# Making the rotation's coefficients from a sorted Delta t, in groups, in a four-layer conditioned residual stack

**Profile.** The page is one execution under the profiler, slowest core; times in us unless marked ns, Lnnn a source line. Parts: engine busy times, 40 slices in busy tenths (PEclk is TensorE's granted clock), DMA queues, the critical chain, the costliest instruction groups (busy, mean ns, idle before and its releaser), DMA issues.

```text
span 1142.7 us, 28433 instructions
## 1 busy us (share of the span) xinstructions
PE 1107.7 (97%) x6076; PEld 929.1 (81%) x6076; DVE 911.9 (80%) x1353; ACT 779.2 (68%) x1824; POOL 675.6 (59%) x819
## 2 busy tenths in 40 slices
PE   7599999999999999999999999999999999999996
PEld 5488888888788888888888888887888888787884
DVE  7488787778987787777978877878877878888876
ACT  4376776767676776767767667767767767676764
POOL 7445556557656556556657556566565566575563
PEclk9799999999999999999999999999999999999999
DMA  8889879998998988899889889988988989798981
GB/s 287 345 275 315 315 279 343 317 310 279 381 337 289 319 326 304 294 330 332 330 306 360 299 291 338 313 300 314 350 306 286 351 310 344 267 378 314 325 290 64
DMA packets 97708, 354.58 MB, mean 310 GB/s; under 512 B 11890, under 2 KB 12022, under 8 KB 80084
## 3 DMA queue, kind: packets, MB, share of 16 engines
q1 hardware_dynamic: 96196, 351.58, 86.6%
q10 hardware_dynamic: 1296, 0.80, 0.2%
HBM read 317.99 MB, written 34.34 MB: 308 GB/s over the span
## 4 chain that ended last, share of the span: by engine, by line
PE 90%; DMA 3%; DVE 2%; issue 2%; ACT 1%; SPq 1%; DVEq 0%; POOL 0%; ACTq 0%; POOLq 0%
PE ps_mix L1115 10%; PE ps_l L1142 10%; PE ps_l L1104 10%; PE ps_l L1088 10%; PE ps_l L1132 10%; PE ps_l L1136 10%; PE ps_hT L1162 9%; PE ps_l L1099 5%; PE ps_l L1092 5%; PE ps_x3T L1152 5%; PE ps_y L1185 2%; PE ps_y L1183 2%; PE ps_y L1182 2%; DMA wup_sb<-Wup 1%; DVE w_lo L901 1%
## 5 line engine op out<-in xcount | busy, mean ns | idle before, releaser
L642 ACT ACTIVATE w_hi<-w_in 128x1024 fp32r<-128x1024 f32 x256 | 270.8, 1058 | 213.5 <-POOL w_in L496 213.5
L901 DVE TENSOR_TENSOR w_lo<-w_in,w_hi 128x1024 fp32r<-128x1024 f32 x256 | 334.7, 1307 | 28.4 <-ACT w_hi L642 27.9
L509 POOL TENSOR_SCALAR var_eps<-square_sum 128x1 f32<-128x1 f32 x128 | 24.4, 190 | 418.6 <-DVE w_lo L901 309.0
L930 DVE TENSOR_TENSOR x<-ps_l,rows 128x512 f32<-128x512 f32 x126 | 87.1, 691 | 119.8 <-PE ps_l L1142 119.6
L688 ACT ACTIVATE x3T<-ps_x3T,minus_bup 128x128 f32<-128x128 f32 x512 | 145.6, 366 | 43.4 <-PE ps_x3T L1152 40.2
L503 POOL TENSOR_TENSOR x_lo<-x_in,x_hi 128x512 fp32r<-128x512 f32 x127 | 164.0, 1291 | 15.0 <-ACT x_hi L618 15.0
L528 POOL TENSOR_TENSOR x_beta<-x,rows 128x512 f32<-128x512 f32 x128 | 169.7, 1326 | 0.0
L496 POOL TENSOR_TENSOR w_in<-w_in,ident 128x512 f32<-128x512 f32 x128 | 164.8, 1288 | 0.0
L1115 PEld LDWEIGHTS ps_mix<-mix,x 128*128 128x128 f32 x1024 | 125.2, 192 | 31.7 <-issue 31.5
L1088 PE MATMUL ps_l<-w_hi,x_hi 128*128 128x512 f32 x512 | 150.4, 416 | 0.0
L1142 PE MATMUL ps_l<-w_lo,x2T_hi 128*128 128x512 f32 x512 | 138.9, 391 | 5.9 <-DVE w_lo L901 5.9
(11 more groups left out here) (158 smaller groups left out, 1846.2 us busy)
## 6 DMA issues: line engine op xcount, KB each, us to landing
w_in<-W SPq DMA_DIRECT2D x128, 1024.0 KB, 6.6
rows<-sample_rows SPq DMA_DIRECT2D x128, 768.0 KB, 7.2
x_in<-xT SPq DMA_DIRECT2D x128, 256.0 KB, 6.1
w_in<-W SPq DMA_DIRECT2D x128, 256.0 KB, 5.1
out<-yb SPq DMA_DIRECT2D x128, 256.0 KB, 6.7
w_in<-W0T SPq DMA_DIRECT2D x7, 1024.0 KB, 5.7
wup_sb<-Wup SPq DMA_DIRECT2D x1, 2560.0 KB, 13.6
w_in<-W0T SPq DMA_DIRECT2D x4, 512.0 KB, 5.9
```

What stands on the lines that cost most here:

```text
L642: act.activation(w2_hi[:, halves[n]], w2_in[s % WB][:, halves[n]], ACT.Copy).then_inc(w2_hi_made, 1)
L901: dve.tensor_tensor(w2_lo[:, half], w2_in[s % WB][:, half], w2_hi[:, half].bitcast(fp32), ALU.subtract).then_inc(w2_lo_made, 1)
```

**Starting point.**

- median of 3 runs: 1145.02 us (1144.66 to 1147.13)
- profiled execution: 1144.5 us, span 1142.7 us
- TensorE (PE) busy: 1107.7 us, 97%
- VectorE (DVE), ScalarE (ACT), GpSimd (POOL) busy: 80%, 68%, 59%
- chain that ended last: PE 90%, DMA 3%, DVE 2%, issue 2%
- DMA: 354.58 MB, mean 310 GB/s
- PE busy in 40 to 45, 45 to 50, 50 to 55, 55 to 60 us: 2.77, 2.20, 0.02, 5.00 us
- granted TensorE clock in these: 0.66, 0.50, 0.50, 0.64 (1.00 before and after)
- DMA share in these: 1.07, 0.96, 1.01, 0.78

**Computes.**

```python
x = x + x @ W0[subject].T + b0[subject]
a, ang = amplitudes ** delta_t, frequencies * delta_t      # per pair of tokens and sample
c, s = a * cos(ang), a * sin(ang)
x = x + stack(c * x_even - s * x_odd, s * x_even + c * x_odd)   # tokens in pairs
x = x + x @ W2[category] + b2[category]
u = x + relu(x @ W1[language] + b1[language]) @ Wup[language] + bup[language]
x = x + layernorm(u) * gamma[language] + beta[language]
```

**Change tried.**

- Delta t is sorted: TensorE multiplies `dt_col`, broadcast over the tokens, with the one-hot matrix, which gives Delta t of every turn on every partition. The loads of amplitudes and frequencies as rows, their spreading by TensorE and the copy go.
- Angles are made by token and turn, 256 columns wide instead of 128, and their sines go straight into `sin1` and `cos1`. The sorting matmuls, the products on VectorE and two copies go.
- Powers are made by GpSimd, for 24 turns before the turns begin (turns 2 to 25, in parts of 8 and 16 columns), and in 13 groups of 8 columns (6 in the last), one at the end of each of turns 1 to 13. GpSimd multiplies them in, with three operations per group.
- Wup's five parts are rounded in turns 3 to 7 instead of 1 to 5, and their rests made in turns 4 to 8 instead of 2 to 6. `RAW` is 7 instead of 5 with five buffers, so blocks 5 and 6 reuse buffers 0 and 1.
- The load of rows for turns 2 and 3 waits for the sines instead of the coefficients.

```diff
-    RAW = 5
+    RAW, RAWB = 7, 5
+    FIRST_ROUNDED = 3
+    COEF_FIRST, COEF_TURN = 24, 8
+    coef_groups = [slice(2, 2 + COEF_FIRST)] + \
+        [slice(n, min(n + COEF_TURN, B)) for n in range(2 + COEF_FIRST, B, COEF_TURN)]
...
+        coef = sb("coef", [N, 2 * B])
+        sin1, cos1 = coef[:, 0:B], coef[:, B:2 * B]
+        dt_sorted = sb("dt_sorted", [N, B])
+        power = sb("power", [N, COEF_FIRST])
...
# load_rows, SyncE
                     sp.wait_ge(x3_made, 2)
-                    sp.wait_ge(coef_made, 2)
+                    sp.wait_ge(trig_made, 1)
...
# SyncE
+                if s >= RAWB:
+                    sp.wait_ge(up_done, s - RAWB + 1)
...
-            for n, tokens_dram in ((0, amp_tok), (1, freq_tok)):
-                sp.dma_start(token_row[:, n * N:(n + 1) * N], tokens_dram.rearrange("n o -> o n")).then_inc(token_row_loaded, 16)
...
             for s in range(HEAD):
                 step(s, s, s)
+                load_raw(RAWB + s, language_of(sp, RAWB + s))
...
# GpSimd
             def powers(places):
                 n = places.stop - places.start
-                pool.tensor_tensor(power[:, places], amp_row[:, 2 * places.start:2 * places.stop:2],
-                                   dt_col.broadcast_to([P, n]), ALU.pow).then_inc(power_made, 1)
+                first = places.start - 2 if places.stop <= 2 + COEF_FIRST else 0
+                pool.tensor_tensor(power[:, first:first + n], pair_amp.broadcast_to([N, n]), dt_sorted[:, places], ALU.pow)\
+                    .then_inc(power_made, 1)
+
+            def coefficients(group, powers_so_far):
+                n = group.stop - group.start
+                pool.wait_ge(power_made, powers_so_far)
+                for part in (sin1, cos1):
+                    pool.tensor_tensor(part[:, group], part[:, group], power[:, 0:n], ALU.mult).then_inc(power_taken, 1)
+                pool.wait_ge(power_taken, 2 * (coef_groups.index(group) + 1))
+                pool.tensor_scalar(cos1[:, group], cos1[:, group], 1.0, None, ALU.add).then_inc(coef_made, 1)
...
-            pool.wait_ge(token_values_made, 1)
-            pool.wait_ge(dt_loaded, 16)
-            powers(slice(0, 8))
-            powers(slice(8, 26))
+            pool.wait_ge(dt_sorted_made, 1)
+            powers(slice(2, 10))
             fold_w2(1)
+            powers(slice(10, 2 + COEF_FIRST))
             pool.wait_ge(ids_made, 3)
             rest_of_x(2)
-            powers(slice(26, 46))
-            powers(slice(46, F))
             fold_w0(2)
+            pool.wait_ge(trig_made, 1)
+            coefficients(coef_groups[0], 2)
             fold_w0(3)
...
                 if s < LAST - 2:
                     fold_w0(s + 3)
+                if s < len(coef_groups):
+                    powers(coef_groups[s])
+                    coefficients(coef_groups[s], 2 + s)
...
# ScalarE
-            act.activation(trig, angle, ACT.Sin).then_inc(trig_made, 1)
-            act.wait_ge(coef_sorted, 1)
-            act.activation(sin1[:, 2:B], ps_y[0][:, 2:B], ACT.Copy).then_inc(coef_made, 1)
-            act.wait_ge(coef_made, 2)
+            act.activation(coef[:, :].rearrange("p (e n) -> p e n", e=2)[:, :, 2:B],
+                           angle.rearrange("p (e n) -> p e n", e=2)[:, :, 2:B], ACT.Sin).then_inc(trig_made, 1)
             make_diag(2)
...
-                if 1 <= s <= len(wup_parts):
+                if FIRST_ROUNDED <= s < FIRST_ROUNDED + len(wup_parts):
                     act.wait_ge(wup_loaded, 16)
-                    round_wup(s - 1)
+                    round_wup(s - FIRST_ROUNDED)
...
# VectorE
-                if 2 <= s < 2 + len(wup_parts):
-                    rest_of_wup(s - 2)
+                if FIRST_ROUNDED < s <= FIRST_ROUNDED + len(wup_parts):
+                    rest_of_wup(s - FIRST_ROUNDED - 1)
...
                 if s == 1:
                     angles(1)
                     finish_l2(1)
-                    coefficients()
                     finish_l0(2)
-                    dve.wait_ge(coef_sorted, 1)
-                    dve.tensor_scalar(cos1[:, 2:B], ps_y[1][:, 2:B], 1.0, None, ALU.add).then_inc(coef_made, 1)
-                    dve.wait_ge(coef_made, 2)
...
# TensorE
+            pe.wait_ge(dt_loaded, 16)
+            pe.matmul(ps_y[1][:, 0:B], dt_col.broadcast_to([P, N]), onehot, start=True, stop=True).then_inc(dt_spread, 1)
...
-            def sort_coefficients():
-
-                pe.wait_ge(rows_copied, 3)
-                pe.wait_ge(coef_wide, 2)
-                pe.matmul(ps_y[0][:, 0:B], sin_of, onehot, start=True, stop=True)
-                pe.matmul(ps_y[1][:, 0:B], cos_of, onehot, start=True, stop=True).then_inc(coef_sorted, 1)
...
                 if s == 1:
-                    sort_coefficients()
-                    pe.wait_ge(coef_made, 2)
+                    pe.wait_ge(rows_copied, 3)
                 up(s - 1, here)
```

More of the change, by code:

```diff
@@ L67, in conditioned_residual_stack @@
         wup_lo = wup_sb[:, :].bitcast(fp32r)
-        wup_raw = [sb(f"wup_raw{i}", [A, D]) for i in range(RAW)]
+        wup_raw = [sb(f"wup_raw{i}", [A, D]) for i in range(RAWB)]
         minus_bup = sb("minus_bup", [P, C * L])
@@ L74, in conditioned_residual_stack @@
         ids = sb("ids", [1, 7 * B], i32)
-        cos1 = sb("cos1", [N, B])
-        sin1 = sb("sin1", [N, B])
+        coef = sb("coef", [N, 2 * B])
+        sin1, cos1 = coef[:, 0:B], coef[:, B:2 * B]
+        dt_sorted = sb("dt_sorted", [N, B])
+        power = sb("power", [N, COEF_FIRST])
         eps = sb("eps", [N, 1])
@@ L131, in conditioned_residual_stack @@
             (stats_cols[:, a:b] for a, b in ((20, 22), (22, 26), (26, 30), (30, 34), (34, 38)))
-        F = N // 2
         scratch = [rows[2][:, n * B:(n + 1) * B] for n in range(12)] + [rows[3][:, n * B:(n + 1) * B] for n in range(6)]
-        irank_row, rank_row, onehot, reached, amp_row, freq_row = scratch[0].bitcast(i32), *scratch[1:6]
-        token_values = rows[2][:, 4 * B:4 * B + 2 * N]
-        sin_of, cos_of = scratch[6:8]
+        irank_row, rank_row, onehot, reached = scratch[0].bitcast(i32), *scratch[1:4]
+        far_places = scratch[7]
         cat_onehot, row_places, picked = scratch[8:11]
-        power = scratch[11][:, 0:F]
-        ang, turns, angle, trig = scratch[12:16]
+        ang, turns = rows[3][:, 0:2 * B], rows[3][:, 2 * B:4 * B]
+        angle = rows[2][:, 4 * B:6 * B]
         compared, same = scratch[16:18]
-        weights = trig
+        weights = scratch[15]
         E = B + 1
@@ L155, in conditioned_residual_stack @@
         id_rows = yb[0][0:1, 0:2 * B].bitcast(i32)
-        token_row, ones_row = yb[0][0:1, 2 * B:2 * B + 2 * N], x3[0][0:1, 0:P]
         KL = K + L
@@ L160, in conditioned_residual_stack @@
         gathered = rows[1]
-        far_places = scratch[6]
         subjects_loaded = sem("subjects_loaded")
@@ L171, in conditioned_residual_stack @@
         dt_loaded = sem("dt_loaded")
-        token_row_loaded = sem("token_row_loaded")
-        token_values_spread = sem("token_values_spread")
-        token_values_made = sem("token_values_made")
+        dt_spread = sem("dt_spread")
+        dt_sorted_made = sem("dt_sorted_made")
         weights_made = sem("weights_made")
@@ L178, in conditioned_residual_stack @@
         cat_made = sem("cat_made")
-        raw_loaded = [sem(f"raw_loaded{i}") for i in range(RAW)]
+        raw_loaded = [sem(f"raw_loaded{i}") for i in range(RAWB)]
         small_loaded = sem("small_loaded")
@@ L209, in conditioned_residual_stack @@
         ids_made = sem("ids_made")
-        coef_wide = sem("coef_wide")
-        coef_sorted = sem("coef_sorted")
         power_made = sem("power_made")
+        power_taken = sem("power_taken")
         chained = sem("chained")
@@ L372, in load_raw @@
             def load_raw(s, lang):
-                sp.dma_start(wup_raw[s][:, :], Wup[:, bass.ds(lang, 1)].rearrange("p o d -> p (o d)"))\
-                    .then_inc(raw_loaded[s], 16)
+                if s >= RAWB:
+                    sp.wait_ge(up_done, s - RAWB + 1)
+                sp.dma_start(wup_raw[s % RAWB][:, :], Wup[:, bass.ds(lang, 1)].rearrange("p o d -> p (o d)"))\
+                    .then_inc(raw_loaded[s % RAWB], 16)
             for n, ids_dram in ((0, category), (1, language)):
                 sp.dma_start(id_rows[:, n * B:(n + 1) * B], ids_dram).then_inc(id_rows_loaded, 16)
-            for n, tokens_dram in ((0, amp_tok), (1, freq_tok)):
-                sp.dma_start(token_row[:, n * N:(n + 1) * N], tokens_dram.rearrange("n o -> o n")).then_inc(token_row_loaded, 16)
             sp.wait_ge(subjects_loaded, 32)
@@ L410, in _ @@
             sp.dma_start(wup_sb[:, :], Wup.rearrange("p l d -> p (l d)")).then_inc(wup_loaded, 16)
-            for s in range(3, RAW):
+            for s in range(3, RAWB):
                 load_raw(s, language_of(sp, s))
@@ L451, in _ @@
             pool.memset(weights, 1.0).then_inc(weights_made, 1)
```

(27 more changed lines are left out.)

**After the run.** The kernel needs nearly the same time, 0.24% less.

| | before | after |
|---|---|---|
| median | 1145.16 us (1144.49 to 1147.56, 13 runs) | 1142.82 us (1141.64 to 1143.94, 13 runs) |
| ratio, 95% interval | | 0.9976 (0.9967 to 0.9984) |
| span of the profiled execution | 1142.7 us | 1140.5 us |

The kernel is faster by 2.3 us, where 6 us were forecast. The time lies inside the stated range, near its upper end.

A forecast was written before the change was run, and what follows sets the result against it. TensorE was taken as the bound through most of the kernel, but not in the opening, where the change acts. Terms: 7 + 1 - 1.5 - 0.5 = 6 us gained, so 1139.0 us, between 1134.0 and 1143.0.

The forecast's parts named there:

- The wait for Wup goes, and the next limit is the landing of the next turn's rows: Opening, turn 2: without ScalarE's 8.00 us wait, the bias next waits for rows landing at about 55 us; 7 us gained.
- Earlier coefficients are worth something: Opening: turn 2's coefficients are there near 39 us, so its rotation starts at about 40.5 us instead of 45.28 us.
- Two token loads fewer in SyncE's list: SyncE's list: two loads leaving, each about half a microsecond of issue, move all later loads forward by up to 1 us.
- TensorE's clock falls in the new stop: Opening: TensorE idles again from about 50 us, so its clock may fall as before; 1.5 us taken off.
- The groups of powers on GpSimd: Thirteen turns: 2.4 us of powers each fit GpSimd's 3.6 us idle time; 0.5 us taken off for VectorE's loss.
- both ways that the prediction had named for a slower kernel: Powers delay the next turn's diagonal fold, or VectorE, by 0.8 us in 13 turns: 10 us lost, 1149 us; slower 0.06.

**Why the prediction was too high.**

The main cause of the measured gain is that ScalarE no longer waits for the 2.5 MB of Wup (8.00 us) between two turns. With that part of the change alone (Wup rounded in turns 3 to 7 and seven turns on unsplit blocks; below, Wup's part) the kernel took 1138.3 us against 1145.0 us. With the coefficients' part alone (made from the sorted Delta t, with the groups of powers on GpSimd) it took 1147.9 us. The whole change, 1142.8 us against 1145.2 us, is a gain of 6.7 us and a loss of some 4.3 us that the coefficients' part brings beside it (2.9 us by itself).

**The wait for Wup goes, and the next limit is the landing of the next turn's rows: 7 us. Right.** The prediction said that turn 2 would next wait for its rows of `sample_rows`. The bias of turn 2 was added 7.17 us earlier, at 54.81 us, after VectorE had waited 7.13 us for the rows. The forecast landing was 55 us. That the 12 us by which TensorE's down projection moved (54.98 to 43.36 us) would not last was right too. With the load of Wup put behind those rows, the bias of turn 2 was added at 50.09 us, so they had stood behind it. The Trainium skill says, in DMA: Bandwidth & Descriptors, under Queues, rings and completion order, that each DMA engine takes a ring's descriptors in order. The trace agrees: the rows took 10.6 us to land behind Wup and 6.8 us ahead of it.

**Earlier coefficients are worth something. Not here.** The prediction took both removed waits as one and did not ask what each was worth alone. With Wup's part alone the rotation of turn 2 started at 45.68 us, as late as before, and the bias of turn 2 still came at 55.23 us. With the earlier coefficients TensorE had one stop of 5.64 us ahead of turn 2's transposes; with Wup's part alone it had stops of 2.7, 1.3 and 1.3 us.

**Two token loads fewer in SyncE's list: up to 1 us. 0.2 us at most.** SyncE waits later anyway, until the table of rows is stored; it issued the first load of rows at 33.22 us instead of 33.41 us, and the rows of turn 2 landed at 54.6 us instead of 54.9 us. This is part of the 7.17 us.

**TensorE's clock falls in the new stop: 1.5 us. Right in kind and nearly in size.** The granted clock was 0.52 from 55 to 60 us, and turns 2 to 3 took 10.27 instead of 8.54 us, 1.73 us more: the transposes and the rotation behind the stop took 1.08 and 1.80 us instead of 0.60 and 1.05 us. With Wup's part alone the clock stayed at 1.00 and they took 8.27 us.

**The groups of powers on GpSimd: 0.5 us. This is the step that failed.** The prediction gave them 2.4 us a turn, against 3.6 us in which GpSimd was idle, and took off 0.5 us for VectorE. But a group beside VectorE's work took about 4.0 us: in the four turns from 5 to 9 the powers took 10.5 us, their products 4.4 us and the additions 1.0 us. One operation of powers took 2.63 us, where 1.6 us were counted. GpSimd was busy 34.33 of these 35.90 us, so there was hardly any room left. Between turns 3 and 15 the changed kernel gave back 2.16 us, 1.69 us of it between turns 5 and 9, where VectorE and ScalarE also have Wup's parts. With the groups moved to turns 10 to 22, turns 5 to 9 took 34.59 us instead of 35.90 us, and GpSimd was busy 18.92 us of them. The later rests of Wup account for 0.36 us of the 2.16 us (with Wup's part alone), so the groups cost about 1.8 us.

The loss went both ways that the prediction had named for a slower kernel, a later fold of the next turn's diagonal and a slower VectorE: ScalarE waited 10.8 us for the folds instead of 8.3 us with the groups moved, and TensorE's weight loads 0.9 us for VectorE's subtractions instead of 0.2 us. It was about 0.2 us a turn and not 0.8 us. How these waits add up to the 1.3 us is not shown. The Trainium skill says, in SBUF — State Buffer, under Who interferes with whom, that a VectorE instruction with two inputs in SBUF contends with a GpSimd instruction that reads SBUF. The trace agrees in part. A subtraction that started 0.06 us behind GpSimd's addition of beta took 2.29 us instead of 1.22 us, and powers that started behind a subtraction took 2.63 us instead of 1.65 us. But where the powers had started first (at 67.72 us, the subtraction at 68.36 us), neither was longer.

**A term was missing: 1.35 us spread over turns 15 to 127, whose work the change does not touch.** These took 956.34 us before and 957.69 us after, 12 ns a turn. With Wup's part alone they took 956.33 us, and with a tile of 608 unused bytes added to that, 958.55 us. The place of the tiles in SBUF may do this, but it is not shown: these are single traces, the two last ones from different chips, and the spans of all runs with and without the unused bytes overlap (1135.8 to 1138.1 us and 1135.5 to 1137.1 us). With later tiles 640 bytes further instead of 608 the changed kernel still took 957.81 us. The cause of this term stays open.

The sum as measured is 7.17 - 1.73 - 2.16 - 1.35 = 1.93 us in turn 127, and 2.2 us in the spans. The forecast was 7 + 1 - 1.5 - 0.5 = 6 us; the largest miss is that of the powers, 1.7 us, ahead of the open term and the token loads.

**What to carry to other kernels.**

When a change takes two waits away, price each alone against the next limit behind them: here one was worth 6.7 us and the other nothing, and work moved to pay for the other cost 2.9 us by itself. Where an engine gets new work, compare its idle time with what the work takes beside its neighbours, and ask what the engine would then do later: here 2.4 us a turn became 4.0 us, and the fold that others wait for came behind it. And a load that is not needed for another twenty microseconds, issued ahead of one that is, sets the next stop; but when the DMA engines are full, reordering only moves the stop.

**What the runs showed of the hardware.**

- Eight columns of powers on 128 partitions took GpSimd 1.65 us while VectorE stood still, and also when VectorE's weight subtraction started 0.6 us behind them (1.22 us). They took 2.63 us when the subtraction had started first.
- A weight subtraction that started just behind GpSimd's addition of beta took 2.29 us instead of 1.22 us.
- Moving later tiles by 608 bytes per partition, with the program otherwise the same, went with 2.2 us more over 112 turns in one trace of each, on different chips (958.55 against 956.33 us). Of eight traces, the two with tiles at their old places have 956.3 us and the six others 957.7 to 958.6 us. The cause is not shown.
- The granted clock fell during the stop of 5.6 us (0.80 from 50 to 55 us, 0.52 after). With Wup's part alone and the 608 unused bytes it fell without such a stop, to 0.50 from 45 to 50 us behind a wait of 2.6 us, and stayed at 1.00 without these bytes with a wait of 2.7 us. The bias of turn 2 was added at 55.31 and 55.23 us: in the first case when TensorE's product was done (the rows had landed at 53.5 us), in the second when the rows landed.
